# A norm's shift column moves from GpSimd to VectorE, with a new order of calls on every engine

### What is the reference?

```python
def _layernorm(x, axis=-1, eps=1e-05):
    m = jnp.mean(x, axis=axis, keepdims=True)
    v = jnp.var(x, axis=axis, keepdims=True)
    return (x - m) / jnp.sqrt(v + eps)

x = x + gated_recurrence(_layernorm(x))   # block-diagonal gates (16 heads), tanh/exp/sqrt, a scan over 256 steps
x = x + lut_ffn(_layernorm(x))            # weights are lut[idx], 16 entries; silu(gate) * up, then down (688 inner)
x = x + feature_attention(_layernorm(x))  # 256 x 256 scores between features, softmax, Wq Wk Wv Wo
x = x + ternary_ffn(_layernorm(x))        # weights quantized to -s, 0, s by groups of 64; silu(gate) * up, rms norm, down (1024 inner)
```

### What was edited?

The call that makes the odd tile's shift column goes from GpSimd to VectorE, where it stands in front of the even tile's norm: directly in five of the eight cases, with one or two calls between in two (norm 2 of sequence 0, norm 3 of sequence 1), and two calls behind it in one (norm 4 of sequence 0). The lists of calls are reordered on all engines; nothing else is computed otherwise. The diff, cut to its core:

```diff
 # GpSimd
-            def ln_shift(k, b):
-                t = b * ST + 1
-                g.tensor_scalar(nr[k][:, t:t + 1], mv[k][:, t, 0:1], rs[k][:, t:t + 1], -1.0, ALU.mult, ALU.mult)._wait_ge(ln_rs[k], b + 1).then_inc(ln_nr[k], 1)
...
             ln_pow(3, 0)
-            ln_shift(3, 0)
             load_ternary(3)
             ln_pow(3, 1)
-            ln_shift(3, 1)
             load_ternary(4)
 # VectorE
+            def ln_shift(k, b):
+                t = b * ST + 1
+                v.tensor_scalar(nr[k][:, t:t + 1], mv[k][:, t, 0:1], rs[k][:, t:t + 1], -1.0, ALU.mult, ALU.mult)._wait_ge(ln_rs[k], b + 1).then_inc(ln_nr[k], 1)
...
             masks(1, 2)
+            ln_shift(1, 0)
             ln_norm_even(1, 0)
 # ScalarE
             def decay(f, b):
+                if (f, b) == (0, 0):
+                    act.wait_ge(sp_d, 9)
...
             def decay_square(f, b):
-                if (f, b) == (0, 0):
-                    act.wait_ge(sp_d, 9)
...
 # TensorE
             lookup(3, 1)
             lookup(3, 2)
+            ln_turn(1, 2)
+            ln_turn(1, 3)
+            gate(1, 1)
             lookup(3, 3)
-            gate(1, 1)
+            turn_back(0)
             lookup(4, 0)
-            turn_back(0)
-            ternary_sum(0, 0)
-            gate(0, 1)
-            ternary_sum(0, 1)
             lookup(4, 1)
             lookup(4, 2)
+            gate(0, 1)
+            ternary_sum(0, 0)
             lookup(4, 3)
...
             qk_product(2)
-            ternary_sum(4, 0)
             qk_product(3)
             ln_turn(4, 0)
-            ternary_sum(4, 1)
+            ternary_sum(4, 0)
             scores(1)
...
             t_up(6, 0)
             t_up(0, 1)
+            t_up(1, 1)
+            t_down(0, 0)
+            t_up(2, 1)
+            t_up(3, 1)
+            t_down(1, 0)
             t_down(2, 0)
-            t_up(1, 1)
-            t_up(2, 1)
+            t_up(4, 1)
             t_up(7, 0)
```

More of the change, by code:

```diff
@@ L382, in _ @@
             identity()
+            spread_rows()
+            head_mask()
+            ln_pow(1, 0)
+            gate_blocks()
             first_step()
[L384 to L388, removed]
             load_ternary(0)
@@ L411, in _ @@
             t_sum_up(3, 0)
+            t_sum_up(1, 1)
             t_sum_up(4, 0)
-            t_sum_up(1, 1)
             t_sum_up(2, 1)
@@ L534, in _ @@
             gate_tanh(1, 0, 0)
+            gate_tanh(1, 1, 0)
+            decay(0, 0)
             decay_square(0, 0)
-            decay(0, 0)
             lookup_high(1)
+            decay_square(1, 0)
+            decay(1, 0)
+            ln_norm_odd(1, 1)
             gate_tanh(0, 0, 0)
-            gate_tanh(1, 1, 0)
             gate_tanh(0, 1, 0)
[L541 to L544, removed]
             multiplier(0)
             ln_copy(1, 1)
+            lookup_high(2)
+            gate_tanh(1, 0, 1)
             ternary_abs(0)
-            gate_tanh(1, 0, 1)
+            ternary_abs(1)
+            lookup_high(3)
+            decay(0, 1)
+            gate_tanh(1, 1, 1)
+            gate_tanh(0, 0, 1)
             ternary_mean(0, 0)
-            lookup_high(3)
-            ternary_abs(1)
+            decay_square(0, 1)
             ternary_mean(0, 1)
-            decay_square(0, 1)
-            gate_tanh(1, 1, 1)
             lookup_high(4)
+            ln_norm_odd(2, 0)
+            decay(1, 1)
+            ln_copy(2, 0)
+            lookup_high(5)
+            gate_tanh(0, 1, 1)
             decay_square(1, 1)
+            multiplier(1)
             ternary_mean(1, 0)
[L558 to L566, removed]
             f_silu(0, 0)
             f_silu(1, 0)
+            f_high(0, 0)
+            lookup_high(6)
             f_silu(2, 0)
-            f_high(0, 0)
-            f_high(1, 0)
-            lookup_high(7)
             f_silu(3, 0)
             ternary_mean(1, 1)
+            f_high(1, 0)
             f_high(2, 0)
-            f_high(3, 0)
             ln_norm_odd(2, 1)
+            lookup_high(7)
             f_silu(4, 0)
@@ L580, in _ @@
             f_silu(5, 0)
+            lookup_high(8)
+            f_high(3, 0)
+            f_silu(0, 1)
             f_high(4, 0)
-            lookup_high(8)
             f_high(5, 0)
-            f_silu(0, 1)
+            f_silu(1, 1)
+            f_silu(2, 1)
             f_high(0, 1)
-            f_silu(1, 1)
+            f_high(1, 1)
+            f_high(2, 1)
+            f_silu(3, 1)
             ternary_out(0)
[L588 to L591, removed]
+            f_high(3, 1)
+            ternary_abs(2)
             f_silu(4, 1)
-            ternary_abs(2)
             ln_norm_odd(3, 0)
-            f_high(3, 1)
-            f_high(4, 1)
             ternary_mean(2, 0)
             ln_copy(3, 0)
+            ternary_mean(2, 1)
+            f_high(4, 1)
             f_silu(5, 1)
-            ternary_mean(2, 1)
+            qk_even(0)
+            f_high(5, 1)
             ternary_out(1)
-            f_high(5, 1)
-            qk_even(0)
             ternary_abs(3)
@@ L607, in _ @@
             ternary_mean(3, 0)
+            v_copy(0)
+            ternary_mean(3, 1)
             ln_norm_odd(3, 1)
-            ternary_mean(3, 1)
-            v_copy(0)
             pb_copy(0)
@@ L614, in _ @@
             ternary_abs(4)
+            qk_even(1)
+            ln_norm_odd(4, 0)
             ternary_mean(4, 0)
-            qk_even(1)
-            ternary_mean(4, 1)
-            ln_norm_odd(4, 0)
             ternary_out(3)
@@ L622, in _ @@
             s_exp(1, 1)
+            ternary_mean(4, 1)
             t_silu(0, 0)
             v_copy(1)
-            t_high(0, 0)
             pb_copy(1)
+            t_silu(1, 0)
             ternary_abs(5)
             t_square(0, 0)
-            t_silu(1, 0)
-            ternary_out(4)
+            t_high(0, 0)
+            t_square(1, 0)
+            ternary_mean(5, 0)
             t_silu(2, 0)
             t_high(1, 0)
-            ternary_mean(5, 0)
+            ternary_mean(5, 1)
             t_silu(3, 0)
-            t_square(1, 0)
+            ln_norm_odd(4, 1)
+            t_silu(4, 0)
             t_high(2, 0)
-            ln_norm_odd(4, 1)
+            ln_copy(4, 1)
             t_square(2, 0)
-            t_silu(4, 0)
-            ln_copy(4, 1)
             t_square(3, 0)
+            t_high(3, 0)
+            ternary_out(4)
+            t_silu(0, 1)
+            t_high(4, 0)
+            t_silu(1, 1)
+            t_square(0, 1)
+            t_high(0, 1)
             t_square(4, 0)
-            ternary_mean(5, 1)
-            t_high(3, 0)
-            t_high(4, 0)
+            t_high(1, 1)
+            t_silu(2, 1)
+            t_square(1, 1)
             t_silu(5, 0)
[L647 to L652, removed]
             t_silu(6, 0)
[L654 to L657, removed]
             t_silu(3, 1)
             t_square(2, 1)
+            t_high(2, 1)
+            t_high(3, 1)
+            t_high(5, 0)
+            t_high(6, 0)
             t_silu(4, 1)
+            t_square(5, 0)
             t_square(3, 1)
             t_silu(7, 0)
-            t_high(3, 1)
+            t_square(4, 1)
+            t_silu(5, 1)
             t_square(6, 0)
[L665 to L669, removed]
             ternary_out(5)
             t_high(4, 1)
+            t_square(7, 0)
+            t_square(5, 1)
+            t_high(7, 0)
             t_silu(6, 1)
-            t_square(5, 1)
             t_high(5, 1)
-            t_high(6, 1)
             t_silu(7, 1)
@@ L678, in _ @@
             t_square(7, 1)
+            t_high(6, 1)
             t_high(7, 1)
@@ L895, in result @@
                                        xr[:, t, :], ALU.mult, ALU.add)._wait_ge(t_y[b], 1).then_inc(y_ok[b], 1)
+            groups()
             clear_blank()
             table_parts()
-            groups()
+            gate_bias()
             table_spread(0)
-            gate_bias()
+            table_spread(1)
             softplus(0)
-            table_spread(1)
             softplus(1)
+            table_spread(2)
             softplus(2)
             softplus(3)
-            table_spread(2)
             softplus(4)
+            softplus(5)
             entries()
-            softplus(5)
             softplus(6)
@@ L915, in _ @@
             ln_stats(1, 0)
-            softplus(7)
             ln_stats(1, 1)
             ln_mean(1, 0)
+            softplus(7)
+            ln_mean(1, 1)
             masks(0, 3)
-            ln_mean(1, 1)
+            ln_var(1, 0)
             masks(1, 0)
-            ln_var(1, 0)
             masks(1, 1)
             masks(1, 2)
+            ln_shift(1, 0)
             ln_norm_even(1, 0)
@@ L927, in _ @@
             masks(2, 0)
+            ln_stats(1, 2)
+            ln_stats(1, 3)
+            ln_mean(1, 2)
+            lookup_low(0)
+            ln_mean(1, 3)
+            masks(2, 1)
             softplus(8)
-            masks(2, 1)
-            lookup_low(0)
-            ln_stats(1, 2)
```

(210 more changed lines are left out.)

11 lines of the change are left out of this document (2 added, 9 removed).

### What does the profiler show before the change?

The page is one execution under the profiler, slowest core; times in us unless marked ns, Lnnn a source line. Parts: engine busy times, 40 slices in busy tenths (PEclk is TensorE's granted clock), DMA queues, the critical chain, the costliest instruction groups (busy, mean ns, idle before and its releaser), DMA issues.

```text
span 126.2 us, 2765 instructions; the slowest of 8 cores (124.1 to 126.2 us)
## 1 busy us (share of the span) xinstructions
PE 116.8 (93%) x1014; PEld 86.4 (68%) x1014; DVE 108.6 (86%) x267; ACT 79.6 (63%) x164; POOL 31.3 (25%) x59
## 2 busy tenths in 40 slices
PE   4999997999999999999999997968999999969990
PEld 1334462555576894999995685724889999959980
DVE  2899999999999999699989987795697769996952
ACT  4100599999996263527487288646788896867520
POOL 6703604002100003001311014033000560493630
PEclk9999999999999999999999999999999999999999
DMA  2999999835000000000600400611500000000004
GB/s 48 224 322 257 284 274 168 245 114 166 8 0 0 5 0 0 5 0 3 83 0 0 83 5 0 66 17 10 76 0 0 5 0 0 0 3 5 0 20 146
DMA packets 5293, 8.34 MB, mean 66 GB/s; under 512 B 544, under 2 KB 3616, under 8 KB 5280
## 3 DMA queue, kind: packets, MB, share of 16 engines
q1 hardware_dynamic: 3648, 6.59, 17.4%
q0 software_dynamic: 1632, 1.57, 9.6%
HBM read 9.21 MB, written 0.52 MB: 77 GB/s over the span
## 4 chain that ended last, share of the span: by engine, by line
PE 45%; DVE 28%; DMA 13%; ACT 6%; issue 5%; POOL 1%; DVEq 0%; POOLq 0%
PE bank L1154 27%; PE bank L1191 12%; DMA q_b<-w_gu 7%; DVE mask L790 6%; DMA q_b<-w_pr 4%; ACT q_a L483 2%; DVE th_lo L885 2%; DVE q_a L858 2%; DVE q_a L854 2%; PE bank L1171 2%; DVE q_c L862 2%; PE bank L1244 2%; DVE f_sh L882 2%; PE bank L1313 1%; DMA gate_s<-gate_small 1%
## 5 line engine op out<-in xcount | busy, mean ns | idle before, releaser
L790 DVE TENSOR_SCALAR mask<-idx,entry 128x2048 bf16<-128x2048 int16 (+1 forms) x36 | 24.5, 710 | 0.0
L1191 PE MATMUL bank<-mask,table 128*32 128x512 bf16 (+1 forms) x432 | 24.2, 368 | 0.0
L368 POOL TENSOR_TENSOR ln_rs<-ln_ve,minus_half 128x2 f32<-128x2 f32 x8 | 8.4, 1050 | 60.9 <-DVE ln_ve L770 60.9
L1191 PEld LDWEIGHTS bank<-mask,table 128*32 128x32 bf16 x432 | 10.5, 96 | 11.1 <-issue 1.8
L1154 PE MATMUL bank<-n_hi,tw 128*128 128x256 f32 x64 | 16.8, 299 | 0.0
L1154 PE MATMUL bank<-n_lo,tw 128*128 128x256 f32 x64 | 15.7, 282 | 0.0
L1154 PE MATMUL bank<-n_hi,fw_hi 128*128 128x256 f32 x44 | 12.9, 294 | 0.0
L1154 PE MATMUL bank<-n_hi,fw_lo 128*128 128x256 f32 x44 | 12.4, 283 | 0.0
L1154 PE MATMUL bank<-n_lo,fw_hi 128*128 128x256 f32 x44 | 12.4, 282 | 0.0
L1154 PEld LDWEIGHTS bank<-n_hi,tw 128*128 128x128 f32 x64 | 12.1, 190 | 0.3
L1154 PEld LDWEIGHTS bank<-n_lo,tw 128*128 128x128 f32 x64 | 12.2, 190 | 0.1
(11 more groups left out here) (133 smaller groups left out, 294.9 us busy)
## 6 DMA issues: line engine op xcount, KB each, us to landing
idx<-gu_idx SPq DMA_DIRECT2D x4, 512.0 KB, 8.1
idx<-dn_idx SPq DMA_DIRECT2D x3, 512.0 KB, 4.5
q_b<-w_gu POOLq DMA_DIRECT2D x4, 256.0 KB, 6.9
idx<-gr_idx SPq DMA_DIRECT2D x2, 384.0 KB, 5.9
xr<-L_attn_x SPq DMA_DIRECT2D x2, 256.0 KB, 7.9
q_b<-w_pr POOLq DMA_DIRECT2D x2, 256.0 KB, 5.0
out<-xr SPq DMA_DIRECT2D x4, 128.0 KB, 1.7
qkw<-L_attn_Wq SPq DMA_DIRECT2D x1, 256.0 KB, 4.4
```

The source lines that it names most:

```text
L368: g.tensor_tensor(rs[k][:, tiles(b)], ve[k][:, tiles(b)], minus_half[:], ALU.pow)._wait_ge(ln_ve[k], b + 1).then_inc(ln_rs[k], 1)
L790: ins = v.tensor_scalar(mask[n % MR][:, :, 0:w], idx[l % IR][:, 0:4 * w].rearrange("p (j w) -> p j w", w=w), entry[:, e:e + 1], None, ALU. ...
L1191: last = mm(lookup_bank(l)[j * QUAD:(j + 1) * QUAD, :], table[:, e, k, :], mask[n % MR][:, j, 0:w], start=(e, k) == (0, 0), stop=(e, k) == ...
```

### How fast was the old version?

| | before |
|---|---|
| median of 3 runs | 128.65 us (127.81 to 128.76) |
| profiled execution | 127.85 us, span of its slowest core 126.2 us |
| spans of the eight cores | 124.1 to 126.2 us |
| TensorE matmul, busy | 116.8 us (93%) |
| VectorE, busy | 108.6 us (86%), 267 instructions |
| ScalarE, busy | 79.6 us (63%) |
| GpSimd, busy | 31.3 us (25%), 59 instructions |

### What was expected?

TensorE, busy almost throughout from 10 to 110 us, was taken as the bound. Terms -0.7 + 0.33 - 1.0 - 1.1 = -2.5 us, about two thirds kept (-1.7 us), gave 127.0 us, range 124.7 to 129.8 us.

### What happened to the run time?

New time over old: 0.9863, so faster.

| | before | after |
|---|---|---|
| median (5 runs each) | 128.13 us (127.80 to 128.76) | 126.28 us (four runs 125.86 to 126.87, one 140.47) |
| ratio, 95% interval | 1 | 0.9863 (0.9825 to 0.9901) |
| profiled execution, its slowest core | 127.85 us, 126.2 us | 125.86 us, 124.3 us |
| spans of the eight cores | 124.1 to 126.2 us | 123.2 to 124.3 us |
| VectorE instructions, GpSimd instructions | 267, 59 | 275, 51 |

The account below looks back on a forecast made before the run.

Parts of the forecast that it names:

- The column's new engine: Shift columns from GpSimd to VectorE: -0.7 us over four attention and ternary norms, +0.33 us for norm 1's two columns.
- The wait for the low parts of the last layer: TensorE's 1.1 us wait for a low part of last-layer activations; second-sequence up-products ahead of down-products remove it: -1.1 us.
- The wait of 1.0 us in front of a ternary sum: TensorE's wait for ScalarE's |w|; the fourth q/k tile's product and a transpose now go first: -1.0 us.
- Keeping two thirds of the sum: Whole kernel: part of a removed wait usually returns at the next one, so -1.7 us is kept of -2.5 us.
- The way to the other side: Recurrence transposes ahead of fifth lookup stall TensorE 1.3 us per sequence, eight VectorE operations add 1.3 us: about 130.5 us.

### Why the prediction held, and which of its steps did not

The forecast was 127.0 us (124.7 to 129.8 us); the kernel took 126.28 us, 0.9863 (0.9825 to 0.9901) of the time before. The main cause of the gain is the order of the calls: with the shift columns made on GpSimd again and the new order kept, the kernel took 126.55 us, a ratio of 0.9853 (0.9819 to 0.9888), as little as with the whole change. The order gains at two places. One is the last stage, from 91 us on, whose new order alone gave a ratio of 0.9913 (0.9884 to 0.9942). The other is the middle, from 76 to 90 us, in which TensorE's list no longer stands behind a block of ternary weights (w_pr, the last layer's down weights) that lands late on some cores. With the new last stage and, in place of the new middle, an earlier load of that block, the kernel took 0.9846 (0.9794 to 0.9899) of the time before.

- **The column's new engine** was counted at -0.7 us (a shorter way to the odd tile at four norms) and +0.33 us (two more operations on a full VectorE). This step is not borne out. The column was quicker on VectorE (0.207 us against 0.331 us), but ScalarE's wait for it in the new order was 2.7 to 4.5 us over the eight cores with the column on VectorE and 2.9 to 4.1 us with it on GpSimd, against 0.6 to 1.6 us in the kernel before: the order lengthened this wait, and who makes the column changed nothing that can be measured. A net of a few tenths of a microsecond is not excluded, as the intervals leave room for about 0.6 us.
- **The wait for the low parts of the last layer**, -1.1 us, was the right place, and the wait is gone. That the order of the last stage alone took about that much off the time (1.2 us on the fastest and on the slowest core) is in part luck. The wait was 1.1 us on cores 0, 4 and 7 and 0.5 us on the other five, so on the fastest core the new order took out more than this wait; what else it took out was not separated.
- **The wait of 1.0 us in front of a ternary sum** was the right place for the wrong reason. It was taken as a fixed wait that two calls put ahead would fill. It follows a load of w_pr that lands late on some cores: in the kernel before, ScalarE waited 0.71 us for it on core 5 and TensorE not at all, while on core 7, the slowest, ScalarE waited 2.19 us and TensorE 0.97 us. And putting the two calls ahead of the sum doesn't pay by itself: done on TensorE alone, in the kernel before, it gave 1.0065 (1.0028 to 1.0102), since ScalarE's list still had the mean of that sum ahead of the q/k copy, and stood 2.97 us for the sum. The kernel after moved both lists, and TensorE waits there on no core. By the Trainium skill's page PSUM — Partial Sum Buffer, section Engine vs sequencer instructions, the queues of ScalarE, VectorE and GpSimd are strictly first in, first out; the trace agrees, as the q/k copy came directly behind that mean, at 86.57 us instead of 83.88 us.
- **Keeping two thirds of the sum** (-1.7 us of -2.5 us) hit the size (the medians lie 1.85 us apart) by luck, and not through the reason given. One term came to nothing that can be measured, and the new order also lost time: in the first 28 us TensorE now stands 0.81 us for a copy of norm 1 and 0.32 us for the recurrence.
- **The way to the other side** that was named, transposes of the recurrence's result in front of the fifth lookup at 1.3 us for each sequence, exists but at 0.32 us for the first sequence and without a wait for the second. The old order of those 28 us inside the new kernel was no better: 128.61 us, ratio 1.0009, with TensorE's granted clock at half for a few microseconds on some cores. What that stretch would be worth in an order of its own is open.

That the new middle does for the slow cores what the earlier load does is read from the traces: in the kernel after, ScalarE waits 1.6 to 2.9 us for the block, TensorE waits behind it on no core, and the core with the longest of these waits (2.88 us) ended at 124.3 us, as did one that had waited 2.1 us. The middle alone was not run. An earlier block (the first of w_gu, at 26 us) also came late on one core with the new last stage alone, and held TensorE for 1.11 us; moving the sums of the first blocks back, besides the earlier load, made the kernel slower than the earlier load alone (0.9941 against 0.9846 of the time before), as ScalarE's list then stood 1.56 us for a later sum.

### What carries over to other kernels?

Where the slowest of several cores is the metric, look at two cores of one execution side by side. Here a wait that was long only on the cores that ended last was for a late transfer, and an earlier start of the transfer took it out; calls that don't need it, put in front, appear to do the same. In kernels whose engines take fixed lists, move a call together with its consumer's place in the other engines' lists; one swap on one engine made this kernel 0.7% slower. Before a longer wait is put down to a new engine, undo the change of engine alone: here the wait stayed, and belonged to the order.

### What did the runs show of the hardware?

Some of VectorE's operations stretched beside GpSimd's additions of the last stage. In the kernel before, rows of VectorE and of GpSimd from 108 us, on core 7:

```profile
109.05 1.24 DVE L854 TENSOR_TENSOR q_a<-q_a,q_c 128x1024 bf16<-128x1024 bf16 x1
110.20 0.74 DVE L882 TENSOR_TENSOR f_sh<-f_sh,bank 128x256 f32<-128x256 f32 x2
110.87 1.26 DVE L858 TENSOR_TENSOR q_a<-q_a,q_b 128x1024 bf16<-128x1024 bf16 x1
112.05 0.94 DVE L885 TENSOR_TENSOR th_lo<-f_sh,th_hi 128x256 fp32r<-128x256 f32 x1
```

```profile
108.99 4.59 POOL L377 TENSOR_TENSOR t_acc<-t_acc,t_sq 128x256 f32<-128x256 f32 x5 [4.61 <-ACT t_sq L526]
```

Operations on two tiles in SBUF took 1.24 and 1.26 us where their like took 0.68 us elsewhere, and 0.94 us instead of 0.42 us; the one of the four with an operand in PSUM (L882) kept its usual time (two in 0.74 us). By the Trainium skill's page SBUF — State Buffer, section Who interferes with whom, a VectorE instruction with two SBUF inputs contends with a GpSimd instruction that reads SBUF, and one with at most one SBUF input, outside the modes that use two ports, doesn't. The trace agrees. The low part that TensorE waited 1.1 us for was one of these.

It is not always VectorE that pays. The same operation and the first of the additions on core 5, then that addition on core 7:

```profile
107.48 0.68 DVE L854 TENSOR_TENSOR q_a<-q_a,q_c 128x1024 bf16<-128x1024 bf16 x1
107.45 1.32 POOL L377 TENSOR_TENSOR t_acc<-t_acc,t_sq 128x256 f32<-128x256 f32 x1 [4.63 <-ACT t_sq L526]
```

```profile
108.99 0.74 POOL L377 TENSOR_TENSOR t_acc<-t_acc,t_sq 128x256 f32<-128x256 f32 x1 [4.61 <-ACT t_sq L526]
```

On cores 0, 4 and 7, the three slowest, VectorE's operation took 1.24 us and the addition 0.74 us; on the other five VectorE's took 0.68 us and the addition 1.3 us. It is on those three that TensorE's wait for the low part was 1.1 us, against 0.5 us.

TensorE's clock fell to half in the middle of a kernel. With the old order of the first 28 us in the new kernel, core 4 waited 2.1 us in one piece for a norm, having had 0.23 us of work in that stretch of 2 us, and the granted clock of the next two stretches was 0.57, until it came back to 1.00 at 26 us. Core 6, which waited 2.2 us, shows the level of the low part in the stretch from 24 us (the number after GpSimd's 0.00 is the granted clock):

```profile
24.00:26.00 2.00, 2.00 (x21) 0.71 (x24) 2.00 (x5) 1.98 (x3) 0.00 (x0) 0.50 0.75 166
```

That is 0.5, or 1.2 GHz. By the Trainium skill's page TensorE: Matmul & The Clock Gate, section What's actually happening, 1.2 GHz is what an idle array is given; the trace agrees, as the fall came directly behind those waits. Cores 3 and 7 of that execution waited 2.1 us at the same place and kept 1.00, so the wait alone doesn't decide it. In the kernels before and after, on all eight profiled cores, the clock stayed at 1.00 until TensorE's work was done.
